# Keeping attention within a sequence: a mask matmul on TensorE, or a multiplication of the exponentials on GpSimd

## The chip, the core and the metric

The kernel runs on one NeuronCore of a Trainium2 chip. The metric is device time in microseconds of one execution, the median of three runs. A core has five engines with a queue of instructions each, executed in order: TensorE (PE, matmuls and transposes; its weight loads are listed as PEld), VectorE (DVE), ScalarE (ACT), GpSimd (POOL) and SyncE (SP, which issues most of the transfers). They meet only at semaphores: an instruction may wait until a semaphore has reached a count, and raises one when it is done.

## The reference

One layer of an audio tower in float32, on 128 sequences of 23 tokens with 512 features:

```python
h = tok(x)                      # norm, 1024x512 projection, norm
xn = layernorm(h)
q = qk_norm(xn @ Wq)            # 16 heads of 128
k = qk_norm(xn @ Wk)            # 4 heads of 128, each used by 4 heads of q
v = xn @ Wv
attn = softmax(q @ k.T / sqrt(128))    # within one sequence of 23 tokens
h = h + (attn @ v) @ Wo
h = h + ffn(layernorm(h))       # shared expert, and 8 routed experts, top 2
```

What matters here: a token attends only to the 23 tokens of its own sequence.

## The kernel before

The program has five stages behind one another: tokenise, attend, route and shared expert, routed experts, combine. The change lies in `attend` (lines 443 to 1030).

**Split numbers.** Most matmuls are done in three passes on pairs of float32r tiles, a high part and a low part: high by high, low by high, high by low. ScalarE writes the high part (a copy that rounds), VectorE the low part (the difference). `products` (L727) issues the three; L730 is its matmul, so most of the stage's matmuls bear that line and are told apart by their tiles.

**Steps.** Tokens are handled in 8 windows of 16 sequences (368 tokens, in tiles of 128, 128 and 112 rows). For each of the 4 key heads and each window there is one unit: project queries, keys and values, normalise and transpose them, attend, and project back with Wo. A unit is spread over two steps of a software pipeline: its front half (projections, norms, transposes) in one step, its rear half (attention, output) in the next, beside the front half of the following unit. There are 33 steps: one with a front half only, 31 with both, one with a rear half only. `steps` writes them for every engine.

**Attention of a unit.** The 16 sequences are taken in 4 groups g of 4 sequences, 92 tokens. A group's scores, for 4 query heads, are one matrix of 92 keys by 368 (4 x 92 queries). They hold all pairs of the 4 sequences, of which only the pairs within one sequence count. Before, the mask takes care of that on TensorE: `scores` (L787) starts with a bf16 matmul of an identity with a 92 x 368 tile of zeros and -16384 (L793), and the three products are added on top in PSUM. The exponential then gives zero outside a sequence. `mask` and `ident_b` are made once by GpSimd at the head of the stage (L596 to L605).

A group then runs through these instructions:
- ScalarE `exponent` (L627): the exponential from PSUM to `e` (L631), then the copy `p_hi` (L636). Both `e` and `p_hi` have two buffers, g % 2.
- VectorE `probs_low` (L905): `p_lo` = `e` - `p_hi` (L907).
- TensorE `attended` (L798): 8 small matmuls with a column of ones to `den_ps` (the softmax sums), then 3 with the values to `o_ps`. It waits for `p_lo`, and for `divide` of the group before, since `o_ps` has one buffer.
- VectorE `reciprocals` (L935), TensorE `spread` (L814, transposes into `den_ps`), ScalarE `take_reciprocals` (L660), VectorE `divide` (L941, L946), ScalarE `out_high`, VectorE `out_low`.

Beside it the front half runs, for four tensors s (query tile 0, keys, query tiles 1 and 2): ScalarE `square` (L638), VectorE `sums` (L910), GpSimd the root (a power of -0.5, L613), VectorE `normalise` (L919), then TensorE `turn` and the two halves of the transposed tile. The roots are all that GpSimd does within a step.

**Order.** Each engine's order within a step is written out by hand: TensorE L839 to L891, VectorE L973 to L1029, ScalarE L685 to L719. On TensorE it is: `scores(0)`, `scores(1)`, `query(0)`, `attended(0)`, `scores(2)`, a part of the keys, `spread(0)`, more keys, `attended(1)`, `scores(3)`, a part of the keys, `spread(1)`, more keys, `attended(2)`, half of `query(1)`, `spread(2)`, the other half, `attended(3)`, and so on to `output(2)`. At the end of a step ScalarE copies and VectorE subtracts a piece of the next head's weights (`aw_hi` L718, `aw_lo` L1029).

Of the kernel before, what the change touches and what calls it, by code (L numbers as in the profile page):

```python
# [433 lines left out]
WCOLS = QW + 2 * HD + DIM  # L434
WPART = WCOLS // 2
EPS_QK = 1e-6
MASKED = -16384.0
BF16 = mybir.dt.bfloat16
TURNS = KV_HEADS * WIN // 2
TURNS_HEAD = WIN // 2  # L440
# [2 lines left out]
def attend(nc, Wq, Wk, Wv, Wo, ident, h_sb, normed_t):  # L443

    with ExitStack() as ctx:
# [23 lines left out]
        p_hi = sb("p_hi", [GT, 2, REP * GT], F32R)  # L469
        p_lo = sb("p_lo", [GT, 2, REP * GT], F32R)  # L470
        o_t = sb("o_t", [P, 2, REP, WT], F32R)
        ident_b = sb("ident_b", [GT, GT], BF16)
        mask = sb("mask", [GT, REP, GT], BF16)
        ones = sb("ones", [GT, 2], F32R)
        rden_col = sb("rden_col", [GT, REP])
        kv_ps = ctx.enter_context(nc.psum_tensor("kv_ps", [P, GPW, 2 * HD], F32))
# [3 lines left out]
        den_ps = ctx.enter_context(nc.psum_tensor("den_ps", [P, DIM], F32))  # L480

        consts = sem("aconsts")
        mask_steps = sem("mask_steps")
        first_in = [sem(f"afirst_in{c}") for c in range(4)]
        w_in = sem("aw_in")
        w_hi_done = sem("aw_hi_done")
# [14 lines left out]

        scores_done = sem("scores_done")
        exp_done = sem("exp_done")
        p_hi_done = sem("p_hi_done")
        p_lo_done = sem("p_lo_done")
        pv_done = sem("pv_done")
# [85 lines left out]
        @block.gpsimd  # L592
        def _(pool):
            pool.memset(minus_half[:], -0.5).then_inc(consts, 1)
            pool.memset(ones[:].bitcast(F32), 1.0).then_inc(consts, 1)
            pool.tensor_copy(ident_b[:], ident[0:GT, 0:GT]).then_inc(consts, 1)  # L596

            pool.memset(mask[:], 0.0).then_inc(mask_steps, 1)
            for j in range(GSEQ):
                part = mask[:, :, j * NPATCH:j * NPATCH + NPATCH]  # L600
                for side, (base, sign) in enumerate(((-j * NPATCH, 1), (j * NPATCH + NPATCH - 1, -1))):
                    pool.wait_ge(mask_steps, 1 + 2 * j + side)
                    pool.affine_select(out=part, in_=part, compare_op=ALU.is_ge, fill=MASKED, base=base,
                                       pattern=[[0, REP], [0, NPATCH]], channel_multiplier=sign)\
                        .then_inc(mask_steps, 1)  # L605
            pool.wait_ge(consts, 3)

            def step(front, rear):
                if front:
                    for s in range(4):  # L610
                        R = GT if s == K else ROWS[TILE_AT[s]]
                        pool.wait_ge(var_ready, 4 * count(front) + s + 1)
                        pool.tensor_tensor(rs[0:R, s, :], var[0:R, s, :], minus_half[0:R, :], ALU.pow)\  # L613
                            .then_inc(rs_ready, 1)
            steps(pool, step)

        @block.scalar
        def _(act):
            for n, (c, half) in enumerate(FIRST_PARTS):
                cols = slice(half * WPART, half * WPART + WPART)  # L620
                act.wait_ge(first_in[n % RAWS], 32 * (n // RAWS + 1))
                act.copy(w_hi[:, 0, c, cols], first_raw[n % RAWS]).then_inc(w_hi_done, 1)

            def step(front, rear):
                f, r = front and count(front), rear and count(rear)

                def exponent(g):  # L627
                    act.wait_ge(scores_done, 4 * r + g + 1)
                    if g >= 2 or not first_step(rear):
                        act.wait_ge(p_lo_done, 4 * r + g - 1)  # L630
                    act.activation(e[:, g % 2, :], turn_ps[0:GT, g % 2, 0:REP * GT], ACT.Exp,  # L631
                                   scale=float(HD) ** -0.5).then_inc(exp_done, 1)
                    if g >= 2 or not first_step(rear):
                        act.wait_ge(pv_done, 4 * r + g - 1)
                    act.wait_ge(exp_done, 4 * r + g + 1)
                    act.copy(p_hi[:, g % 2, :], e[:, g % 2, :]).then_inc(p_hi_done, 1)  # L636

                def square(s):  # L638
                    act.wait_ge(raw_done, 4 * f + s + 1)
                    if s or not first_step(front):  # L640
                        act.wait_ge(summed, 4 * f + s)
                    else:

                        act.wait_ge(w_lo_done, 2 * KC)
                    if s == K:
                        act.activation(squares[0:GT, :].rearrange("p (g d) -> p g d", g=GPW), kv_ps[0:GT, :, 0:HD],
                                       ACT.Square).then_inc(squared, 1)
                    else:
                        j = TILE_AT[s]
                        act.activation(squares[0:ROWS[j], :], proj_ps[0:ROWS[j], j % 2, :], ACT.Square)\  # L650
                            .then_inc(squared, 1)

                def values_high():
                    if rear:
                        act.wait_ge(pv_done, 4 * r + 4)

                    act.wait_ge(normalised, 4 * f + K + 1)
                    act.copy(v[:, 0], kv_ps[0:GT, :, HD:2 * HD]).then_inc(v_hi_done, 1)

                def take_reciprocals(g):  # L660
                    act.wait_ge(rden_spread, 4 * r + g + 1)
                    if g or not first_step(rear):
                        act.wait_ge(o_norm_ready, 4 * r + g)
                    act.copy(rden[:], den_ps[:, 0:REP * GT]).then_inc(rden_taken, 1)

                def out_high(g):
                    act.wait_ge(o_norm_ready, 4 * r + g + 1)
                    if g == 0 and not first_step(rear):
                        act.wait_ge(out_done, TPW * r)
                    act.copy(o_t[:, 0, :, g * GT:g * GT + GT], o_norm[:].rearrange("p (h t) -> p h t", h=REP))\  # L670
                        .then_inc(o_hi_done, 1)

                def turned_high(s):
                    act.wait_ge(turned, 4 * f + s + 1)
                    if rear:
                        act.wait_ge(scores_done, 4 * r + 4)
                    if s == K:
                        act.copy(k_t[:, 0, :], turn_ps[:, s % 2, 0:WT]).then_inc(turned_hi, 1)
                    else:
                        j, R = TILE_AT[s], ROWS[TILE_AT[s]]  # L680
                        act.copy(q_t[:, 0, :, j * P:j * P + R],  # L681
                                 turn_ps[:, s % 2, 0:REP * R].rearrange("p (h t) -> p h t", h=REP))\
                            .then_inc(turned_hi, 1)

                if rear:  # L685
                    exponent(0)
                    exponent(1)
                if front:
                    square(0)
                if rear:  # L690
                    exponent(2)
                    take_reciprocals(0)
                    out_high(0)
                    exponent(3)
                    take_reciprocals(1)
                    out_high(1)
                if front:
                    square(K)
                if rear:
                    take_reciprocals(2)  # L700
                    out_high(2)
                if front:
                    square(2)
                    turned_high(0)
                if rear:
                    take_reciprocals(3)
                    out_high(3)
                if front:
                    square(3)
                    values_high()  # L710
                    for s in range(1, 4):
                        turned_high(s)
                    into, c, cols = next_part(front)
                    act.wait_ge(w_in, 32 * (f + 1))
                    if rear:

                        act.wait_ge(out_done, TPW * (r + 1))
                    act.copy(w_hi[:, bass.ds(into, 1), bass.ds(c, 1), cols].rearrange("p a b n -> p (a b n)"), w_raw[:])\  # L718
                        .then_inc(w_hi_done, 1)  # L719
            steps(act, step)  # L720

        @block.tensor
        def _(pe):
            pe.wait_ge(mask_steps, 1 + 2 * GSEQ)
            pe.wait_ge(consts, 3)

            def products(out, pairs, start, stop):  # L727

# [7 lines left out]
            def step(front, rear):  # L736
# [50 lines left out]
                def scores(g):  # L787
# [2 lines left out]
                    if g >= 2:  # L790
                        pe.wait_ge(exp_done, 4 * r + g - 1)
                    out = turn_ps[0:GT, g % 2, 0:REP * GT]
                    pe.matmul(out, ident_b[:], mask[:].rearrange("p h t -> p (h t)"), start=True, stop=False)  # L793
                    k_hi, k_lo = (k_t[:, k, g * GT:g * GT + GT] for k in range(2))
                    q_hi, q_lo = (q_t[:, k, :, g * GT:g * GT + GT] for k in range(2))
                    products(out, ((k_hi, q_hi), (k_lo, q_hi), (k_hi, q_lo)), False, True).then_inc(scores_done, 1)

                def attended(g):  # L798
                    pe.wait_ge(p_lo_done, 4 * r + g + 1)
# [1214 lines left out]
```

## Time and profile before

| | us |
|---|---|
| median of three runs | 2177.27 |
| lowest and highest | 2175.94, 2178.63 |
| span of the profiled execution | 2175.7 |
| TensorE busy | 1989.5 |
| VectorE busy | 1250.6 |
| ScalarE busy | 900.0 |
| GpSimd busy | 459.3 |

The span runs from the first to the last instruction of the profiled execution. Busy times are sums over the whole span; the page also cuts the span into 40 slices, and TensorE shows a 9 (90% or more) in nearly all of those of attention, which lasts from about 218 to 1328 us. Matmul records overlap, as matmuls are pipelined: what one costs is read from the distance between starts. A wait is put down to the semaphore that came last by the profile.

### The profile page before, as it was taken

To read this page: it belongs to the slowest core of one execution; us is meant where nothing else is said; L and a number is where in the kernel's file an instruction comes from. 1 tells how busy PE (TensorE), PEld (TensorE's weight loads), DVE (VectorE), ACT (ScalarE), POOL (GpSimd) and SP (SyncE) were. 2 spreads that over 40 slices of the span, in tenths; PEclk is the share of its full clock that TensorE was granted. 3 is DMA by queue.
4 is the path that set the end of the run, shared out by engine and by line. 5 is a ranking of instruction groups with operands and counts; after the bars stand their busy time and mean duration, and the time that the engine had idled before them with its cause. 6 is when DMAs were issued, how large, how long until landed. Compare 5 with 4: busy or idle time off the path is not lost. (4 is left out here: it accounts for less than half of the span.)

```text
span 2175.7 us, 37789 instructions
## 1 busy us (share of the span) xinstructions
PE 1989.5 (91%) x12417; PEld 1722.3 (79%) x12417; DVE 1250.6 (57%) x2597; ACT 900.0 (41%) x1694; POOL 459.3 (21%) x804
## 2 busy tenths in 40 slices
PE   5997699999999999999999995999969999999960
PEld 4875588888888888888888875988768998999850
DVE  4997355555555555555555553545256676667635
ACT  2453233333343333333333332422156666666620
POOL 2555111111111111111101102212622111211126
PEclk9998799999999999999999995999979999999985
DMA  4343412111111011111110105562087777777738
GB/s 116 128 144 111 144 35 68 61 41 67 36 66 67 34 67 64 38 67 48 53 67 34 67 6 155 166 204 66 20 251 223 231 227 229 222 232 227 229 98 265
DMA packets 149023, 254.21 MB, mean 117 GB/s; under 512 B 43808, under 2 KB 97184, under 8 KB 143856
## 3 DMA queue, kind: packets, MB, share of 16 engines
q1 hardware_dynamic: 125840, 197.86, 28.7%
q0 software_dynamic: 14496, 40.03, 6.9%
q10 hardware_dynamic: 8640, 15.73, 1.9%
q8 instruction: 25, 0.41, 0.1%
q14 instruction: 22, 0.18, 0.0%
HBM read 201.55 MB, written 52.01 MB: 117 GB/s over the span
## 5 line engine op out<-in xcount | busy, mean ns | idle before, releaser
L613 POOL TENSOR_TENSOR rs<-var,aminus_half 128x4 f32<-128x4 f32 (+2 forms) x128 | 129.1, 1009 | 935.7 <-DVE var L916 935.7
L730 PE MATMUL proj_ps<-aw_hi,hn 128*128 (+2 forms) x768 | 248.9, 406 | 19.4 <-DVE aw_lo L899 16.9
L730 PE MATMUL proj_ps<-aw_hi,o_t 128*128 (+3 forms) x768 | 250.8, 408 | 2.3 <-DVE o_t L951 2.3
L1830 PE MATMUL egu_ps<-ext_hi,ew_hi 128*128 128x256 f32 x840 | 239.0, 285 | 4.0 <-DVE ext_lo L1893 4.0
L1830 PE MATMUL egu_ps<-ext_hi,ew_lo 128*128 128x256 f32 x840 | 235.7, 281 | 0.0
L1830 PE MATMUL egu_ps<-ext_lo,ew_hi 128*128 128x256 f32 x840 | 235.6, 280 | 0.0
L730 PE MATMUL kv_ps<-aw_hi,hn 128*92 (+1 forms) x1024 | 191.9, 285 | 3.9 <-DVE aw_lo L899 3.9
L730 PEld LDWEIGHTS proj_ps<-aw_hi,hn 128*128 128x128 f32 (+1 forms) x768 | 136.7, 187 | 47.1 <-issue 20.7
L1830 PEld LDWEIGHTS egu_ps<-ext_hi,ew_hi 128*128 128x128 f32 x840 | 159.0, 189 | 15.1 <-issue 10.6
L1878 DVE TENSOR_TENSOR ew_lo<-eraw,ew_hi 128x896 fp32r<-128x896 f32 x120 | 130.7, 1089 | 64.5 <-ACT ew_hi L1764 64.5
L730 PEld LDWEIGHTS proj_ps<-aw_hi,o_t 128*128 128x128 f32 (+1 forms) x768 | 134.9, 185 | 33.6 <-DVE o_t L951 2.6
L1830 PEld LDWEIGHTS egu_ps<-ext_hi,ew_lo 128*128 128x128 f32 x840 | 159.2, 190 | 0.0
L1830 PEld LDWEIGHTS egu_ps<-ext_lo,ew_hi 128*128 128x128 f32 x840 | 159.1, 189 | 0.0
L730 PE MATMUL proj_ps<-aw_lo,hn 128*128 (+3 forms) x384 | 152.7, 398 | 0.0
L730 PE MATMUL proj_ps<-aw_lo,o_t 128*128 (+2 forms) x384 | 151.8, 395 | 0.0
L730 PEld LDWEIGHTS kv_ps<-aw_hi,hn 128*92 128x92 f32 x1024 | 143.1, 160 | 5.6 <-DVE aw_lo L899 4.3
L730 PE MATMUL kv_ps<-aw_lo,hn 128*92 (+1 forms) x512 | 144.3, 282 | 0.0
L913 DVE TENSOR_REDUCE ssq<-scratch 128x4 f32<-128x512 f32 (+2 forms) x128 | 87.7, 685 | 75.8 <-ACT scratch L650 52.1
L971 DVE TENSOR_TENSOR h_sb<-proj_ps,h_sb 128x512 f32 (+3 forms) x96 | 66.0, 688 | 112.8 <-PE proj_ps L730 112.8
L681 ACT CAST q_t<-turn_ps 128x512 fp32r<-128x512 f32 (+1 forms) x96 | 54.6, 569 | 183.7 <-PE turn_ps L783 183.6
L1421 PE MATMUL gu_ps<-sxt,sw_hi 128*128 128x368 f32 x448 | 117.7, 337 | 4.3 <-DMA sxt<-normed_t 4.3
L1757 ACT CAST ew_hi<-eraw 128x896 fp32r<-128x896 f32 x120 | 112.6, 939 | 20.0 <-DMA eraw<-in_L_ffn_w 20.0
(216 smaller groups left out, 4804.8 us busy)
## 6 DMA issues: line engine op xcount, KB each, us to landing
hn<-normed_t SPq DMA_DIRECT2D x32, 1472.0 KB, 7.1
eraw<-in_L_ffn_w SPq DMA_DIRECT2D x120, 224.0 KB, 2.9
eraw<-in_L_ffn_w SPq DMA_DIRECT2D x120, 192.0 KB, 3.3
eraw<-in_L_ffn_w SPq DMA_DIRECT2D x90, 256.0 KB, 3.6
routed_out<-y ACTq DMA_DIRECT2D x60, 256.0 KB, 3.3
sxt<-normed_t SPq DMA_DIRECT2D x8, 1472.0 KB, 7.7
normed_t<-ht POOLq DMA_DIRECT2D x16, 512.0 KB, 4.0
normed_t<-fht SPq DMA_DIRECT2D x16, 512.0 KB, 4.1
```

The costliest lines, as they stand in the source:

```text
L613: pool.tensor_tensor(rs[0:R, s, :], var[0:R, s, :], minus_half[0:R, :], ALU.pow)\
L681: act.copy(q_t[:, 0, :, j * P:j * P + R], turn_ps[:, s % 2, 0:REP * R].rearrange("p (h t) -> p h t", h=REP))\
L730: mm = pe.matmul(out, lhs, rhs, start=start and n == 0, stop=stop and n == len(pairs) - 1)
L913: dve.tensor_reduce(ssq[0:R, s, :], squares[0:R, :].rearrange("p (h d) -> p h d", h=REP), AX.X, ALU.add).then_inc(summed, 1)
L971: dve.tensor_tensor(tile, proj_ps[0:R, (j + 1) % 2, :], tile, ALU.add).then_inc(h_added, 1)
L1421: mm = pe.matmul(gu_ps[:, m % 2, k, 0:WT], lhs, rhs, start=c == 0 and q == 0, stop=c == KC - 1 and q == 2)
L1757: act.copy(w13_hi[:, i, c], raw[:, c]).then_inc(w_hi_done, 1)
L1830: mm = pe.matmul(gu_ps[:, m, k, :], lhs, rhs[:, i, c, :], start=c == 0 and q == 0, stop=c == KC - 1 and q == 2)
L1878: dve.tensor_tensor(w13_lo[:, i, c], raw[:, c], w13_hi[:, i, c].bitcast(F32), ALU.subtract)
```

## The change

The scores start with the first product. The exponentials are multiplied in place, on GpSimd, by a float32 tile `same` of ones within a sequence and zeros outside (made at the head of the stage as the mask was). ScalarE's copy to `p_hi` waits for that multiplication and becomes a function of its own, `probs_high`, so that both first exponentials stand ahead of both first copies. GpSimd's roots are put in order with the multiplications: two multiplications, root 0, two multiplications, roots 1 to 3.

```diff
-        ident_b = sb("ident_b", [GT, GT], BF16)
-        mask = sb("mask", [GT, REP, GT], BF16)
+        same = sb("same", [GT, REP, GT])
...
-            pool.tensor_copy(ident_b[:], ident[0:GT, 0:GT]).then_inc(consts, 1)
-
-            pool.memset(mask[:], 0.0).then_inc(mask_steps, 1)
+            pool.memset(same[:], 1.0).then_inc(same_steps, 1)
...
-                    pool.affine_select(out=part, in_=part, compare_op=ALU.is_ge, fill=MASKED, base=base,
+                    pool.affine_select(out=part, in_=part, compare_op=ALU.is_ge, fill=0.0, base=base,
...
             def step(front, rear):
-                if front:
-                    for s in range(4):
-                        R = GT if s == K else ROWS[TILE_AT[s]]
-                        pool.wait_ge(var_ready, 4 * count(front) + s + 1)
-                        pool.tensor_tensor(rs[0:R, s, :], var[0:R, s, :], minus_half[0:R, :], ALU.pow)\
-                            .then_inc(rs_ready, 1)
+                def within(g):
+                    n = 4 * count(rear) + g
+                    pool.wait_ge(exp_done, n + 1)
+                    pool.tensor_tensor(e[:, g % 2, :], e[:, g % 2, :], same[:].rearrange("p h t -> p (h t)"), ALU.mult)\
+                        .then_inc(within_done, 1)
+
+                def root(s):
+                    R = GT if s == K else ROWS[TILE_AT[s]]
+                    pool.wait_ge(var_ready, 4 * count(front) + s + 1)
+                    pool.tensor_tensor(rs[0:R, s, :], var[0:R, s, :], minus_half[0:R, :], ALU.pow)\
+                        .then_inc(rs_ready, 1)
+
+                if rear:
+                    within(0)
+                    within(1)
+                if front:
+                    root(0)
+                if rear:
+                    within(2)
+                    within(3)
+                if front:
+                    for s in range(1, 4):
+                        root(s)
...
+                def probs_high(g):
                     if g >= 2 or not first_step(rear):
                         act.wait_ge(pv_done, 4 * r + g - 1)
-                    act.wait_ge(exp_done, 4 * r + g + 1)
+                    act.wait_ge(within_done, 4 * r + g + 1)
                     act.copy(p_hi[:, g % 2, :], e[:, g % 2, :]).then_inc(p_hi_done, 1)
...
                 if rear:
                     exponent(0)
                     exponent(1)
+                    probs_high(0)
+                    probs_high(1)
                 if front:
                     square(0)
                 if rear:
                     exponent(2)
+                    probs_high(2)
                     take_reciprocals(0)
                     out_high(0)
                     exponent(3)
+                    probs_high(3)
                     take_reciprocals(1)
                     out_high(1)
...
-            pe.wait_ge(mask_steps, 1 + 2 * GSEQ)
-            pe.wait_ge(consts, 3)
+            pe.wait_ge(consts, 2)
...
                     out = turn_ps[0:GT, g % 2, 0:REP * GT]
-                    pe.matmul(out, ident_b[:], mask[:].rearrange("p h t -> p (h t)"), start=True, stop=False)
...
-                    products(out, ((k_hi, q_hi), (k_lo, q_hi), (k_hi, q_lo)), False, True).then_inc(scores_done, 1)
+                    products(out, ((k_hi, q_hi), (k_lo, q_hi), (k_hi, q_lo)), True, True).then_inc(scores_done, 1)
```

## Rows read from the trace of the kernel before

**Rows 1.** The page's first part: busy us (share of the span) and instructions by engine.
```profile
PE 1989.5 (91%) x12417; PEld 1722.3 (79%) x12417; DVE 1250.6 (57%) x2597; ACT 900.0 (41%) x1694; POOL 459.3 (21%) x804
```

**Rows 2.** Table of stretches: window, length, busy us (instructions), granted clock, DMA share, GB/s.
```profile
300.00:700.00 400.00, 397.82 (x2550) 343.38 (x2549) 220.46 (x445) 155.17 (x313) 48.83 (x49) 1.00 0.16 56
```

**Rows 3.** TensorE in order of time, one attention step: start us, us, line, out<-in.
```profile
693.65 0.32 PE L793 MATMUL turn_ps<-mask,ident_b 92*92 92x368 bf16 x1
...
693.68 0.79 PE L730 MATMUL turn_ps<-q_t,k_t 128*92 128x368 f32 x3
...
694.97 0.63 PE L730 MATMUL proj_ps<-aw_hi,hn 128*128 x2
...
697.76 0.17 PE L730 MATMUL den_ps<-ones,p_hi 92*92 92x2 f32 x1
...
698.95 0.32 PE L793 MATMUL turn_ps<-mask,ident_b 92*92 92x368 bf16 x1
...
702.74 0.17 PE L730 MATMUL den_ps<-ones,p_hi 92*92 92x2 f32 x1
...
707.73 0.17 PE L730 MATMUL den_ps<-ones,p_hi 92*92 92x2 f32 x1
...
726.88 0.32 PE L793 MATMUL turn_ps<-mask,ident_b 92*92 92x368 bf16 x1
```

**Rows 4.** ScalarE in order of time, same step.
```profile
694.59 0.47 ACT L631 ACTIVATE e<-turn_ps 92x368 f32<-92x368 f32 x1
...
695.15 0.50 ACT L636 CAST p_hi<-e 92x368 fp32r<-92x368 f32 x1
...
695.56 0.46 ACT L631 ACTIVATE e<-turn_ps 92x368 f32<-92x368 f32 x1
...
697.96 0.60 ACT L650 ACTIVATE scratch<-proj_ps 128x512 f32<-128x512 f32 x1 [1.35 <-PE proj_ps L730]
```

**Rows 5.** VectorE in order of time, same step.
```profile
694.81 0.83 DVE L1029 TENSOR_TENSOR aw_lo<-aw_raw,aw_hi 128x640 f32 x1 [0.16 <-ACT aw_hi L718]
...
695.68 0.54 DVE L907 TENSOR_TENSOR p_lo<-e,p_hi 92x368 fp32r<-92x368 f32 x1
...
698.59 0.69 DVE L913 TENSOR_REDUCE ssq<-scratch 128x4 f32<-128x512 f32 x1 [1.41 <-ACT scratch L650]
...
700.69 0.69 DVE L926 TENSOR_TENSOR normed<-proj_ps,rs 128x512 f32<-128x512 f32 x1 [1.12 <-POOL rs L613]
...
701.30 0.53 DVE L907 TENSOR_TENSOR p_lo<-e,p_hi 92x368 fp32r<-92x368 f32 x1
...
701.75 0.53 DVE L946 TENSOR_TENSOR scratch<-o_ps,scratch 128x368 f32<-128x368 f32 x1
...
706.34 0.53 DVE L946 TENSOR_TENSOR scratch<-o_ps,scratch 128x368 f32<-128x368 f32 x1
```

**Rows 6.** GpSimd: the step's first root, then groups by form (count, busy us, mean ns).
```profile
699.56 1.01 POOL L613 TENSOR_TENSOR rs<-var,aminus_half 128x4 f32<-128x4 f32 x1 [12.75 <-DVE var L916]
...
L203 POOL TENSOR_SCALAR b_wide<-zeros,b_col 128x128 f32<-128x128 f32 x8 | 4.7, 598 | 11.0 <-DMA bias_row<-in_L_tok_b 11.0
...
L214 POOL TENSOR_TENSOR shift<-mv,minus_one 128x1 f32<-128x1 f32 x32 | 6.1, 189 | 0.0
...
L603 POOL TENSOR_SCALAR_AFFINE_SELECT mask<-mask 92x92 bf16<-92x92 bf16 x8 | 2.3, 291 | 1.2
...
L598 POOL MEMSET mask<- 92x368 bf16 x1 | 0.4, 402 | 0.0
```

**Rows 7.** GpSimd and VectorE in order of time, tokenising stage.
```profile
51.40 0.59 POOL L211 TENSOR_TENSOR ve<-mv,eps 128x1 f32<-128x1 f32 x1 [4.41 <-DVE mv L373]
...
51.23 0.70 DVE L406 SCALAR_TENSOR_TENSOR proj<-proj,mv,g_row 128x512 f32<-128x512 f32 x1
```

**Rows 8.** TensorE in order of time, the stage's last step.
```profile
1300.80 0.28 PE L730 MATMUL den_ps<-ones,p_hi 92*92 92x2 f32 x1 [1.65 <-DVE scratch L946]
```

**Rows 9.** The page's groups: the stage's projections on TensorE and their idle time.
```profile
L730 PE MATMUL proj_ps<-aw_hi,hn 128*128 (+2 forms) x768 | 248.9, 406 | 19.4 <-DVE aw_lo L899 16.9
```

More of the change, by code:

```diff
@@ L436 @@
 EPS_QK = 1e-6
-MASKED = -16384.0
 BF16 = mybir.dt.bfloat16
@@ L482, in attend @@
         consts = sem("aconsts")
-        mask_steps = sem("mask_steps")
+        same_steps = sem("same_steps")
         first_in = [sem(f"afirst_in{c}") for c in range(4)]
@@ L503, in attend @@
         exp_done = sem("exp_done")
+        within_done = sem("within_done")
         p_hi_done = sem("p_hi_done")
@@ L595, in _ @@
             pool.memset(ones[:].bitcast(F32), 1.0).then_inc(consts, 1)
-            pool.tensor_copy(ident_b[:], ident[0:GT, 0:GT]).then_inc(consts, 1)
-            pool.memset(mask[:], 0.0).then_inc(mask_steps, 1)
+            pool.memset(same[:], 1.0).then_inc(same_steps, 1)
             for j in range(GSEQ):
-                part = mask[:, :, j * NPATCH:j * NPATCH + NPATCH]
+                part = same[:, :, j * NPATCH:j * NPATCH + NPATCH]
                 for side, (base, sign) in enumerate(((-j * NPATCH, 1), (j * NPATCH + NPATCH - 1, -1))):
-                    pool.wait_ge(mask_steps, 1 + 2 * j + side)
-                    pool.affine_select(out=part, in_=part, compare_op=ALU.is_ge, fill=MASKED, base=base,
+                    pool.wait_ge(same_steps, 1 + 2 * j + side)
+                    pool.affine_select(out=part, in_=part, compare_op=ALU.is_ge, fill=0.0, base=base,
@@ L604, in _ @@
                                        pattern=[[0, REP], [0, NPATCH]], channel_multiplier=sign)\
-                        .then_inc(mask_steps, 1)
-            pool.wait_ge(consts, 3)
+                        .then_inc(same_steps, 1)
+            pool.wait_ge(same_steps, 1 + 2 * GSEQ)
+            pool.wait_ge(consts, 2)
             def step(front, rear):
-                if front:
-                    for s in range(4):
-                        R = GT if s == K else ROWS[TILE_AT[s]]
-                        pool.wait_ge(var_ready, 4 * count(front) + s + 1)
-                        pool.tensor_tensor(rs[0:R, s, :], var[0:R, s, :], minus_half[0:R, :], ALU.pow)\
-                            .then_inc(rs_ready, 1)
+                def within(g):
[11 more added lines that the diff above has]
+                    within(1)
+                if front:
+                    root(0)
[5 more added lines that the diff above has]
+                        root(s)
```

## The prediction

> **What bounds the kernel now.** The page's first part comes first: TensorE (PE) is busy for 91% of the span and no other engine for more than 57% [rows 1]. That is a mean over stages, so the table of stretches is read next: in a 400 us stretch inside the attention stage TensorE is busy for 397.82 us at a granted clock of 1.00 (the upper level, 2.4 GHz), VectorE (DVE) for 55%, ScalarE (ACT) for 39%, GpSimd (POOL) for 12% [rows 2]. Then comes TensorE's own order of time for one step of that stage, from one `scores(0)` to the next: 726.88 - 693.65 = 33.23 us, wall to wall [rows 3]. The stage is bound by what TensorE has queued, and what leaves its queue is a gain only while everything that feeds it stays ahead. How far ahead is read off the other engines' order of time in the same step [rows 4 to 6]. All times below are microseconds after 693.65, the start of `scores(0)`.
>
> **What goes.** Two `scores` groups (mask and three products each) take 694.97 - 693.65 = 1.32 us, 0.66 us each [rows 3]. Its four matmuls stream 368 columns each, so the mask is a quarter of it, 0.165 us, and four of them make 0.66 us in each of the 31 steps with both a front and a rear half, and in the one with a rear half only: 21 us in all if nothing else becomes late. From below: the first product is recorded as starting 0.03 us after the mask, so part of the mask's time may be a start-up that the first product would pay instead; then the gain is 128 x 0.03 = 4 us. From above: the mask's recorded 0.32 us [rows 3] gives 41 us. I take 21. The copy of the identity that leaves GpSimd's preamble, and TensorE's wait for the mask, are worth nothing: TensorE's first matmul of the stage waits 16.9 us for weights, behind which that preamble is hidden [rows 9].
>
> **What comes.** 128 multiplications of 92 x 368 float32 on GpSimd, four a step, between the exponential and the copy to `p_hi`. No such instruction is in the trace. I call its time T. Lower bound: a memset of 92 x 368 (written, nothing read) takes 0.40 us. Upper bound: GpSimd's only wide float32 arithmetic is the 128-column add of L203, 0.598 us; against the 0.189 us of a one-column instruction that is 3.2 ns a column, and 0.189 + 367 x 0.0032 = 1.37 us. Nearer in kind: the affine select over 92 columns, one input read and one output written, takes 0.291 us, that is 0.102 us more than the one-column instruction, or 1.1 ns a column [rows 6]. The multiplication reads two inputs; if its time goes with what it reads, it is 2.2 ns a column and T = 0.189 + 367 x 0.0022 = 1.0 us. I take 1.0 us, between the ends.
>
> The Trainium skill (GPSIMD Engine Reference, Elementwise — side-by-side cycle accounting) speaks against this change: two-input elementwise work is said to be about twice as slow on GpSimd as on VectorE, since both inputs come through one read port, and an addition over 2048 float32 columns is given as 4497 ns. An estimate from that figure, with 0.19 us for one column, is 0.19 + 367 x 0.0021 = 0.96 us, and the sum below would come to 2202 us.
>
> **What hides it, and what does not.** GpSimd has the room (four T is 4 us of 33). The question is the chains on which TensorE waits. Three of its steps hang on probabilities: `attended(0)`, `attended(1)`, `attended(2)`.
>
> First, the start. `exponent(0)` runs at 0.94 to 1.41 behind the weight copy on ScalarE, in both kernels. But VectorE's `aw_lo` subtraction runs at 1.16 to 1.99 [rows 5] and reads two tensors in SBUF. Where GpSimd meets such an instruction it waits: a one-column add that takes 0.19 us alone took 0.59 us and ended at 51.99, 0.06 after VectorE's two-input operation begun at 51.23 ended (51.93) [rows 7]. So the first multiplication gets going at 1.99, and with the second right behind it both are done at 1.99 + 2T = 3.99. `probs_low(0)` reads two SBUF tensors as well and starts behind them: 4.02, plus its 0.54, so `attended(0)` may start at 4.6. TensorE, two masks earlier than before, is there at 0.99 + 2.79 = 3.78 (the query projection takes 697.76 - 694.97 = 2.79). Stall: 0.8 us, or 2T - 1.2.
>
> Second, `attended(1)` needs `divide(0)` done, since both use `o_ps`. Before, that divide ended at 701.75 + 0.53, that is 8.63, and TensorE came at 9.09 [rows 3, 5]. Now the chain is: second multiplication done 3.99; GpSimd to the next engine 0.12 (root done 700.57, normalise 700.69); `probs_high(1)` 4.11; `square(0)`, queued behind it on ScalarE, 0.41 later at 4.52; `sums(0)` 0.63 later at 5.15; the root 0.97 later at 6.12, taking 1.01, to 7.13 [rows 4 to 6]. The third multiplication stands behind that root in GpSimd's queue although its exponentials are ready (`scores(2)` ends at 4.6 + 1.19 + 0.495 = 6.29, the exponential some 0.7 later): 7.13 + T = 8.13. Then 0.12, `probs_high(2)` 8.25, `probs_low(2)` 0.53 later at 8.78, and only behind it on VectorE's queue `divide(0)`, 0.45 later at 9.23, done 9.76 [rows 4, 5]. `attended(1)` starts at 9.8 = 6.8 + 3T. TensorE, with the first stall, gets there at 4.6 + 1.19 + 0.495 + 3.13 = 9.42. Stall 0.4; `attended(1)` is 0.71 later than the 9.09 of before, with three masks already gone.
>
> Third, `attended(2)` needs `divide(1)`, done at 706.34 + 0.53, which is 13.22, against TensorE at 14.08: 0.86 us of cover, of which 0.05 goes to the handoff. The new instruction and its extra handoff put T + 0.11 into that chain: stall T - 0.70 = 0.3 us. `attended(3)` has a multiplication issued together with the third group's work and is not late; the short wait of `spread(3)` stays as it is.
>
> Sum per step: 0.71 + 0.30 - 0.165 (the fourth mask) = 0.845 us, in general 4T - 3.155. 31 steps make 26.2 us. In the last step, which has no front half, nothing covers the chain (TensorE already waits 1.65 us there [rows 8]): 1.6 for the first pair and 0.95 for each of the next two groups, 3.5 us. Together +29.7 us. The span is 2175.7 us; the median of the runs, 2177.3, is 1.6 above it, which I take for what lies around the span. Forecast: 2177.3 + 29.7 = 2207 us.
>
> **Rivals.** *A quick multiplication.* Time turns on T alone, 124 us for each us of it: break-even, the last step counted, is at T = 0.77. At 0.60 `attended(0)` is not held, `attended(1)` is by 0.27 (there `square(0)` is bound by the projection's end), so a step is 0.39 shorter: -12 + 2 = 2167 us. At the lower bound, 0.40, it is 0.59 shorter: 2177 - 18 + 1.5 = 2160 us. For it: memset and select stream well under 1.2 ns a column. Against: none of them reads two inputs. Chance 0.20.
>
> *Balance.* T between 0.70 and 0.82: the masks' 0.66 us are given back almost exactly, 2171 to 2184 us, 2177 in the middle. Chance 0.14.
>
> *A slow multiplication,* as the wide add of L203: T = 1.37, a step 2.3 us longer, 72 + 5, 2254 us. Its input has a column vector to fetch that this multiplication lacks. Chance 0.09. Beside it stands the clock: in the last step the `den_ps` matmul behind a wait of 1.65 us takes 0.28 us [rows 8] where its like took 0.17 [rows 3]. Stalls of 0.8, 0.4 and 0.3 in a step of 34 us are shorter and far apart, so I give a falling clock no case of its own.
>
> **How the numbers follow.** The forecast has T from 0.82 to 1.2: 0.57, with its own range 2184 to 2232. Within 0.2% of 2177 (2173 to 2181.6), about what a measurement of this kernel can tell from no change, lies most of the balance: 0.12. Faster takes the quick case and a little of the balance, 0.22; slower the rest, 0.66. The range leaves out the quick end below T = 0.62 and the slow end beyond T = 1.22: 2168 to 2235.
>
> **What would show it.** On GpSimd, 128 multiplications, the first of each step begun or drawn out until `aw_lo` ends, and a mean near 1.0 us. On TensorE, `den_ps` matmuls idle for about 0.8 us a step on `p_lo` and 0.7 us on the divide (L946); the step 34.1 us long, clock still 1.00. On VectorE, `divide(0)` 1.1 us later in the step. It is wrong if T is under 0.8, or if the multiplication does not wait for `aw_lo`: then both multiplications are done 0.5 us earlier and a step is about 0.5 us cheaper, 15 us in all, still slower than before.

## The result, and the profile after

The changed kernel takes 2212.03 us in the median (2210.08 to 2213.22, 4 runs) against 2177.95 of the kernel before: the ratio is 1.016, with a 95% interval of 1.0146 to 1.0174. It is 34 us slower; 2207 was forecast. The profiled execution has a span of 2208.3 us, 32.6 more than before.

The page's first part, busy us, share of the span and instructions, and its line of the new instruction:

```profile
PE 1985.3 (90%) x12289; PEld 1703.3 (77%) x12289; DVE 1254.8 (57%) x2597; ACT 892.8 (40%) x1694; POOL 599.8 (27%) x931
...
L611 POOL TENSOR_TENSOR e<-e,same 92x368 f32<-92x368 f32 x128 | 139.4, 1098 | 408.2 <-ACT e L647 407.0
```

TensorE has its 128 mask matmuls less (12417 before, [rows 1]), GpSimd 128 multiplications more. GpSimd is still idle for 73% of the span: it is not its load that costs. In the same stretch as [rows 2], TensorE's idle time grew from 2.2 to 14.7 us, at the same granted clock of 1.00 (columns as there):

```profile
300.00:700.00 400.00, 385.33 (x2429) 326.66 (x2428) 216.34 (x434) 148.29 (x304) 96.59 (x92) 1.00 0.15 52
```

Where it is idle is seen in its order of time, two steps behind one another. A step begins with the two `scores` groups (now six products); the `den_ps` rows are `attended(0)`, `(1)` and `(2)`:

```profile
704.15 1.17 PE L751 MATMUL turn_ps<-q_t,k_t 128*92 128x368 f32 x6
...
705.16 0.63 PE L751 MATMUL proj_ps<-aw_hi,hn 128*128 x2
...
708.55 0.21 PE L751 MATMUL den_ps<-ones,p_hi 92*92 92x2 f32 x1 [0.44 <-DVE p_lo L927]
...
713.78 0.21 PE L751 MATMUL den_ps<-ones,p_hi 92*92 92x2 f32 x1 [0.19 <-DVE scratch L966]
...
719.00 0.21 PE L751 MATMUL den_ps<-ones,p_hi 92*92 92x2 f32 x1 [0.18 <-DVE scratch L966]
...
738.18 1.17 PE L751 MATMUL turn_ps<-q_t,k_t 128*92 128x368 f32 x6
...
743.06 0.21 PE L751 MATMUL den_ps<-ones,p_hi 92*92 92x2 f32 x1 [0.92 <-DVE p_lo L927]
...
772.65 1.18 PE L751 MATMUL turn_ps<-q_t,k_t 128*92 128x368 f32 x6
```

Three waits a step that were not there before: `attended(0)` on `p_lo` (L927, before L907), `attended(1)` and `(2)` on the divide (L966, before L946). The idle time in brackets is less than the delay, as the recorded end of a matmul lies some 0.2 us behind the start of what could follow it; so delays are read from starts. `attended(0)` starts 4.40 and 4.88 us after the step's beginning; TensorE could have been there at 3.81, as it is without the multiplications (`a1` below). The steps are 34.03 and 34.47 us long, in turn; before, the two in their place were 33.23 and 33.17. Three steps stand apart, those in which the key head changes: there TensorE waits for new weights ahead of `attended(0)`, which starts some 5.2 us into the step in both kernels, and the step takes 34.27 before and 35.07 now.

GpSimd's queue in the same two steps (the first two multiplications stand in one row):

```profile
705.61 2.30 POOL L611 TENSOR_TENSOR e<-e,same 92x368 f32<-92x368 f32 x2 [8.29 <-ACT e L647]
709.99 1.01 POOL L617 TENSOR_TENSOR rs<-var,aminus_half 128x4 f32<-128x4 f32 x1 [2.08 <-DVE var L936]
711.04 0.98 POOL L611 TENSOR_TENSOR e<-e,same 92x368 f32<-92x368 f32 x1
716.27 0.97 POOL L611 TENSOR_TENSOR e<-e,same 92x368 f32<-92x368 f32 x1 [4.25 <-ACT e L647]
...
739.86 2.56 POOL L611 TENSOR_TENSOR e<-e,same 92x368 f32<-92x368 f32 x2 [8.55 <-ACT e L647]
```

One multiplication takes 0.97 us (T was put at 1.0, [rows 6]). The pair at the step's start takes 2.30 and 2.56 instead of 1.9, because of what VectorE does beside it:

```profile
705.32 0.82 DVE L1049 TENSOR_TENSOR aw_lo<-aw_raw,aw_hi 128x640 f32 x1 [0.16 <-ACT aw_hi L740]
707.61 0.70 DVE L927 TENSOR_TENSOR p_lo<-e,p_hi 92x368 fp32r<-92x368 f32 x1 [1.46 <-ACT p_hi L654]
...
713.10 0.53 DVE L966 TENSOR_TENSOR scratch<-o_ps,scratch 128x368 f32<-128x368 f32 x1
...
718.32 0.53 DVE L966 TENSOR_TENSOR scratch<-o_ps,scratch 128x368 f32<-128x368 f32 x1
...
739.83 0.83 DVE L1049 TENSOR_TENSOR aw_lo<-aw_raw,aw_hi 128x640 f32 x1 [0.64 <-ACT aw_hi L740]
```

`aw_lo` ends at 706.14 and the pair 1.77 us later, at 707.91; in the second step at 740.66 and 742.42, 1.76 later. So the pair's reads wait for `aw_lo`, as in [rows 7]. `p_lo` at 707.61 meets the second multiplication and takes 0.70 us where it took 0.54 [rows 5].

**Where the 32.6 us went.** The weight copies `aw_hi` mark the steps. The first and the last of the 32 are 1036.54 us apart before and 1067.46 after: 30.9 us for 31 intervals. In the last step TensorE comes to the output 25.6 us after that copy, 22.7 before: 2.9. The first copy comes 1.6 us earlier. In sum that is 30.9 + 2.9 - 1.6 = 32.2 of the 32.6, which leaves 0.4 for all the other stages.

### The profile page after: what moved, and what is told of

It reads as the page before. It is cut to its first block and busy times, and to the rows that moved or that the text cites. A ratio compares the mean times of both kernels' runs of the same rounds, so it can differ in the third digit from the quotient of the medians.

```text
span 2208.3 us, 37711 instructions
## 1 busy us (share of the span) xinstructions
PE 1985.3 (90%) x12289; PEld 1703.3 (77%) x12289; DVE 1254.8 (57%) x2597; ACT 892.8 (40%) x1694; POOL 599.8 (27%) x931
## 5 line engine op out<-in xcount | busy, mean ns | idle before, releaser
L611 POOL TENSOR_TENSOR e<-e,same 92x368 f32<-92x368 f32 x128 | 139.4, 1098 | 408.2 <-ACT e L647 407.0
L927 DVE TENSOR_TENSOR p_lo<-e,p_hi 92x368 fp32r<-92x368 f32 x128 | 74.5, 582 | 179.1 <-ACT p_hi L654 179.1
L751 PEld LDWEIGHTS den_ps<-ones,p_hi 92*92 92x92 f32 x512 | 83.5, 163 | 74.8 <-issue 62.3
```

The costliest lines, as they stand in the source:

```text
L611: pool.tensor_tensor(e[:, g % 2, :], e[:, g % 2, :], same[:].rearrange("p h t -> p (h t)"), ALU.mult)\
L751: mm = pe.matmul(out, lhs, rhs, start=start and n == 0, stop=stop and n == len(pairs) - 1)
L927: dve.tensor_tensor(p_lo[:, g % 2, :], e[:, g % 2, :], p_hi[:, g % 2, :].bitcast(F32), ALU.subtract)\
```

## The experiments

The theory: TensorE's masks were worth what they take, 20 us; the time went into three waits, at `attended(0)`, `(1)` and `(2)`, each of them the latency of a multiplication on a chain that had less cover than that. Rivals: the masks were nearly free; the meeting of GpSimd and VectorE at the start of the step is the whole loss; GpSimd's instructions have a fixed price. Every time below is the median, beside 2175.0 to 2176.0 us for the kernel before on the same chip.

**The gain by itself: `a1_no_multiply`.**

```diff
-                if rear:
-                    within(0)
-                    within(1)
...
-                if rear:
-                    within(2)
-                    within(3)
...
-                    act.wait_ge(within_done, 4 * r + g + 1)
+                    act.wait_ge(exp_done, 4 * r + g + 1)
```

> The changed kernel without the four multiplications of a step: the scores are not masked at all, so this leaves out the masking. Theory (the masks' time is TensorE's own, and what was lost came from the multiplication's latency): no wait is left but the short one of spread(3), each step is 4 x 0.155 us shorter than the 33.22 us of before, 32 steps give 20 us: 2158 us. Rival (the mask was nearly free, as the first product pays its start-up instead): 4 to 9 us shorter, 2169 to 2174 us.

Measured: 2155.88 us, ratio 0.9915 (0.9898 to 0.9931), 19.7 us under the kernel before. The masks were worth their full time; the rival falls. So the multiplications cost not 34 but 54 us. This run keeps the new orders of ScalarE and of the roots, so these have no part in the loss. Its TensorE, for comparison with the rows above (`attended(0)` at 3.81, `(1)` 4.82 behind it, `(2)` 4.84 behind that):

```profile
716.17 1.17 PE L745 MATMUL turn_ps<-q_t,k_t 128*92 128x368 f32 x6
...
719.98 0.17 PE L745 MATMUL den_ps<-ones,p_hi 92*92 92x2 f32 x1
...
724.80 0.17 PE L745 MATMUL den_ps<-ones,p_hi 92*92 92x2 f32 x1
...
729.64 0.17 PE L745 MATMUL den_ps<-ones,p_hi 92*92 92x2 f32 x1
```

**Gain and cost together: `a2_mask_kept`.** The changed kernel with the mask matmul ahead of the products again.

```diff
+                    pe.matmul(out, ident_b[:], mask[:].rearrange("p h t -> p (h t)"), start=True, stop=False)
...
-                    products(out, ..., True, True).then_inc(scores_done, 1)
+                    products(out, ..., False, True).then_inc(scores_done, 1)
```

> The changed kernel with the mask matmuls put back, so both are done. Theory (attended(0) and attended(1) are released by the chain through GpSimd, not by TensorE's queue, so TensorE has the masks of scores(0), (1) and (2) for nothing): only the mask of scores(3), ahead of attended(2)'s chain, counts, 0.155 us a step: 2212 + 5 = 2217 us. Rival (gain and cost add up): the 20 us of the masks come back in full: 2232 us.

Measured: 2221.61 us, ratio 1.0216 (1.0199 to 1.0233), some 12 us over the changed kernel's 34. So of the masks' 20 us the changed kernel keeps 12; 5 were expected. Two masks a step count, not one, and the trace shows which was forgotten. In the changed kernel the third multiplication starts at 711.04, right behind the root, but its exponentials come at nearly the same time (first row; the second is the fourth group's):

```profile
710.49 0.47 ACT L647 ACTIVATE e<-turn_ps 92x368 f32<-92x368 f32 x1 [1.50 <-PE turn_ps L751]
...
715.72 0.47 ACT L647 ACTIVATE e<-turn_ps 92x368 f32<-92x368 f32 x1 [1.48 <-PE turn_ps L751]
```

The first ends at 710.96, 0.04 before the root (711.00) and 0.08 before the multiplication. The same 0.08 lies between exponential and multiplication in the fourth group (716.19 and 716.27), where no root is in the way, while behind a root that comes last the multiplication starts 0.04 before the root's recorded end (`b1` below: 705.29 and 705.33). So the exponentials release it in the changed kernel already, by a hair, and a mask ahead of them counts in full: with it `attended(1)` starts 5.38 us behind `attended(0)` instead of 5.23, `attended(2)` 5.38 behind that instead of 5.22. GpSimd in this run waits for the exponentials:

```profile
714.50 1.01 POOL L621 TENSOR_TENSOR rs<-var,aminus_half 128x4 f32<-128x4 f32 x1 [2.15 <-DVE var L941]
715.67 0.98 POOL L615 TENSOR_TENSOR e<-e,same 92x368 f32<-92x368 f32 x1 [0.16 <-ACT e L651]
```

**Half the latency: `a3_half_columns`.** Heads 2 and 3 of a group are not masked.

```diff
-  pool.tensor_tensor(e[:, g % 2, :], e[:, g % 2, :], same[:]...
+  pool.tensor_tensor(e[:, g % 2, 0:2 * GT], e[:, g % 2, 0:2 * GT], same[:, 0:2]...
```

> The multiplication covers 184 of the 368 columns, so two of four heads are not masked. Theory (time goes with the latency T of one multiplication, four-fold per step once it is over the cover): T about 0.58 us, attended(0) late by 0.25 us in the mean of two steps, attended(1) by about 0.1, attended(2) not: a step 0.27 us shorter than before, 2171 us. Rival (a fixed price per GpSimd instruction or per collision on the SBUF port): hardly better than 2212, over 2195 us. A line from 2158 (no multiplication) to 2212 (T = 0.97) would give 2190 us.

Measured: 2172.56 us, ratio 0.9987 (0.9977 to 0.9997). The instruction (shortest, median and longest ns):

```profile
L611 POOL TENSOR_TENSOR e<-e,same x128: 564/582/1247, 256.3 to 1297.3; 92x184 f32<-92x184 f32 x128
```

With 0.58 us instead of 0.97 the loss of 34 us turns into a gain of 3, at the edge of what the runs tell apart: 37 us for 0.39 us of T. There is no fixed price of the instruction that matters, and no straight line from 0, by which this run would have come to 2190: the first part of T falls within the cover.

**Which group costs: `a4_first_pair_only` and `b1_last_pair_only`.** The multiplications of groups 2 and 3, or of 0 and 1, are left out, and `probs_high` of those waits for the exponential.

```diff
-                if rear:
-                    within(2)
-                    within(3)
```

> Only groups 0 and 1 are multiplied, groups 2 and 3 are not masked. Theory (three separate stalls): the one at attended(0) stays, 0.84 us against a TensorE that is 0.31 us earlier; those at attended(1) and attended(2) go. A step is 33.22 - 0.62 + 0.84 = 33.44 us: 2178 + 7 + 1 = 2186 us. Rival (the lock between aw_lo and the first multiplication is the whole loss): 2212 us, as both of the collisions are here.

Measured: 2185.02 us, ratio 1.0048 (1.0032 to 1.0065), 1 us from the theory's figure and 27 from the rival's.

> Only groups 2 and 3 are multiplied, groups 0 and 1 are not masked. Theory (three separate stalls): none at attended(0); the third multiplication stands behind the root in GpSimd's queue and attended(1) is late by 0.57 us, attended(2) by 0.27: a step is 33.22 - 0.62 + 0.84 = 33.44 us, 2186 us. Rival (the lock between VectorE and the first two multiplications is the whole loss): no collision is left, 2158 us.

Measured: 2191.76 us, ratio 1.0073 (1.0056 to 1.009), 6 us more than expected. Against 2155.88 without any, the first pair costs 29 us, the last pair 36, both together 54, less than the sum: where `attended(0)` is not late, `attended(1)` loses 0.63 us behind it (5.45 in this run against 4.82), where it is, 0.4. The first wait gives cover to the second. The rival of the meeting at the step's start alone falls with `b1`: no multiplication runs beside `aw_lo` there. TensorE, VectorE and GpSimd in that run:

```profile
698.72 1.18 PE L750 MATMUL turn_ps<-q_t,k_t 128*92 128x368 f32 x6
...
707.98 0.21 PE L750 MATMUL den_ps<-ones,p_hi 92*92 92x2 f32 x1 [0.47 <-DVE scratch L965]
```

```profile
706.84 0.54 DVE L926 TENSOR_TENSOR p_lo<-e,p_hi 92x368 fp32r<-92x368 f32 x1 [0.70 <-ACT p_hi L653]
707.30 0.53 DVE L965 TENSOR_TENSOR scratch<-o_ps,scratch 128x368 f32<-128x368 f32 x1
```

```profile
704.32 1.01 POOL L616 TENSOR_TENSOR rs<-var,aminus_half 128x4 f32<-128x4 f32 x1 [12.43 <-DVE var L935]
705.29 0.98 POOL L610 TENSOR_TENSOR e<-e,same 92x368 f32<-92x368 f32 x1
```

The chain is there as worked out: root, third multiplication behind it, `p_lo`, and behind that the divide, which ends at 707.83, 0.15 before `attended(1)`. The two waits are 0.63 and 0.34 us where 0.57 and 0.27 were put, which is most of the 6 us.

**The start of the step: `b2_weights_early`.** All four multiplications; the weight copy and subtraction stand between two transposed tiles, where both engines have idle time.

```diff
-                    for s in range(1, 4):
+                    for s in range(1, 3):
                         turned_high(s)
                     into, c, cols = next_part(front)
                     act.wait_ge(w_in, 32 * (f + 1))
-                    if rear:
-                        act.wait_ge(out_done, TPW * (r + 1))
+                    if rear and not first_step(rear):
+                        act.wait_ge(out_done, TPW * r)
                     act.copy(w_hi[...], w_raw[:]).then_inc(w_hi_done, 1)
+                    turned_high(3)
```

On VectorE the subtraction moves from the step's end to between `turned_low(2)` and `add(1)`. The copy waits for the outputs of the step before, as those of its own step are not done at that place.

> All four multiplications; ScalarE's copy aw_hi and VectorE's subtraction aw_lo stand earlier in the step, between the transposed tiles of query 1 and 2, where both engines are idle. Theory: exponent(0) starts 0.3 to 0.5 us earlier, the first multiplication is not held and takes 0.97 us, the stall at attended(0) goes, and attended(1) is late by 0.57, attended(2) by 0.27: a step of 33.44 us, 2186 us. Rival (the latency of the multiplications alone, not where the first one starts): 2205 us and over.

Measured: 2188.09 us, ratio 1.0061 (1.0044 to 1.0077). The pair on GpSimd, and TensorE:

```profile
696.99 1.92 POOL L611 TENSOR_TENSOR e<-e,same 92x368 f32<-92x368 f32 x2 [8.17 <-ACT e L647]
```

```profile
695.66 1.18 PE L751 MATMUL turn_ps<-q_t,k_t 128*92 128x368 f32 x6
...
704.96 0.21 PE L751 MATMUL den_ps<-ones,p_hi 92*92 92x2 f32 x1 [0.37 <-DVE scratch L966]
...
710.18 0.21 PE L751 MATMUL den_ps<-ones,p_hi 92*92 92x2 f32 x1 [0.18 <-DVE scratch L966]
```

The pair takes 1.92 us, twice 0.97, and starts 1.33 us into the step. `attended(0)` starts at 3.89, 0.08 later than in `a1`: nearly all of that wait is gone; the two on the divide stay.

**The divide: `b3_divide_first`.** ScalarE and VectorE take the divide's work ahead of the next group's probabilities.

```diff
-                    probs_high(2)
                     take_reciprocals(0)
+                    probs_high(2)
...
-                    probs_low(2)
                     divide(0)
+                    probs_low(2)
                     out_low(0)
                     reciprocals(1)
-                    probs_low(3)
                     divide(1)
+                    probs_low(3)
```

On ScalarE `probs_high(3)` goes behind `take_reciprocals(1)` in the same way.

> All four multiplications; on ScalarE take_reciprocals(0) and (1) stand ahead of probs_high(2) and (3), on VectorE divide(0) and (1) ahead of probs_low(2) and (3), so attended(1) and (2) do not wait for a multiplication of a later group. Theory: these two stalls go, the one at attended(0) stays: a step of 33.44 us, 2186 us. Rival (attended(1) and (2) are late because TensorE's order behind the first stall is): 2212 us.

Measured: 2184.33 us, ratio 1.004 (1.0025 to 1.0054). The mirror image: TensorE waits on `p_lo` at `attended(0)`, and no more on the divide.

```profile
694.03 1.18 PE L751 MATMUL turn_ps<-q_t,k_t 128*92 128x368 f32 x6
...
698.47 0.21 PE L751 MATMUL den_ps<-ones,p_hi 92*92 92x2 f32 x1 [0.49 <-DVE p_lo L927]
...
727.33 1.18 PE L751 MATMUL turn_ps<-q_t,k_t 128*92 128x368 f32 x6
...
732.21 0.21 PE L751 MATMUL den_ps<-ones,p_hi 92*92 92x2 f32 x1 [0.93 <-DVE p_lo L927]
```

**Both: `b4_both`.** The edits of `b2` and `b3` together.

> All four multiplications, with both moves: weights early and divide first. Theory: no stall is left that the kernel of before had not, the masks' time is all gain: 32.6 us a step, 2158 to 2162 us, faster than both. Rival (the lock or GpSimd's occupancy costs beyond the chains): 2178 us and over.

Measured: 2156.79 us, ratio 0.9916 (0.99 to 0.9933): faster than the kernel before by 18.6 us, and within 1 us of `a1`, which does no multiplication at all. But `a1` has its weights late, and the move alone is worth some 3 us (`c1` below). Step by step the multiplications still cost a little: 32.72 us a step against 32.60 in `a1`, as `attended(0)` starts at 3.90 and not at 3.81. Over 31 steps that is 4 us, where 32.6 a step and nothing left were expected:

```profile
715.92 1.17 PE L751 MATMUL turn_ps<-q_t,k_t 128*92 128x368 f32 x6
...
719.82 0.21 PE L751 MATMUL den_ps<-ones,p_hi 92*92 92x2 f32 x1
```

The same stretch of 400 us as before shows TensorE busy again, with GpSimd doing as much as in the changed kernel:

```profile
300.00:700.00 400.00, 398.63 (x2554) 343.42 (x2554) 226.09 (x452) 158.11 (x318) 96.30 (x98) 1.00 0.16 55
```

**What the early weights give alone: `c1_before_weights_early`.** The edit of `b2` on the kernel before.

> The kernel of before (mask on TensorE, no multiplication) with the weight copy and subtraction moved early in the step, as in b2. It tells how much of b2's and b4's gain is the move itself. Theory (before, the start of exponent(0) had cover at attended(0), so the move is worth nothing within a step; only the longer step at each change of head, about 1 us and three or four of them, gets shorter): 2175 - 4 = 2171 us. Rival (the move gains in every step, whatever the multiplication): 0.5 us a step, 2160 us.

Measured: 2171.95 us, ratio 0.9986 (0.9976 to 0.9995). 3 us, the steps at a change of head: those three take 33.21 us and not 34.27, the others are as long as before. So of the 18.6 us of `b4` some 15 are the masks', of 20, and 3 come from the move.

**Another engine: `c2_multiply_on_vector`.** The changed kernel's order, the multiplications on VectorE.

```diff
+                def within(g):
+                    dve.wait_ge(exp_done, 4 * r + g + 1)
+                    dve.tensor_tensor(e[:, g % 2, :], e[:, g % 2, :], same[:].rearrange("p h t -> p (h t)"), ALU.mult)\
+                        .then_inc(within_done, 1)
...
                 if rear:
+                    within(0)
+                    within(1)
                     probs_low(0)
                     probs_low(1)
```

`within(2)` stands ahead of `normalise(0)`, `within(3)` ahead of `probs_low(3)`.

> The changed kernel with the four multiplications on VectorE, in its queue: the first two ahead of probs_low(0), the third ahead of normalise(0), the fourth ahead of probs_low(3); nothing else is moved. Theory (what decides is the latency of one multiplication on the chains, and VectorE has 45% of idle time): about 0.53 us each like the other 92 x 368 operations of VectorE, attended(0) at 3.7 to 3.9 us, no stall at attended(1) and (2): 32.6 to 32.8 us a step, 2156 to 2162 us, although VectorE gets 68 us more to do. Rival (VectorE's queue is what the steps wait for; another 2 us a step on it delays the norms): 2178 us or more.

Measured: 2168.48 us, ratio 0.9969 (0.9957 to 0.9982). Faster than before, but 6 us short of the expected range. One multiplication takes 0.54 us. In every second step TensorE still waits at `attended(0)`, which starts 4.33 us into the step; in the others it starts at 3.85:

```profile
719.59 1.17 PE L739 MATMUL turn_ps<-q_t,k_t 128*92 128x368 f32 x6
...
723.92 0.21 PE L739 MATMUL den_ps<-ones,p_hi 92*92 92x2 f32 x1 [0.36 <-DVE p_lo L921]
```

It is the step in which `aw_lo` starts late, the same alternation as in the changed kernel. That had its test:

**`c3_vector_weights_early`.** The edits of `c2` and `b2` together.

> c2 (multiplications on VectorE) with the weight copy and subtraction moved early, as in b2. c2 came out at 2168 us where 2156 to 2162 were expected; in every second step its TensorE still waits at attended(0) for 0.36 us and more, where aw_lo starts 0.48 us later than in the other. Theory (that later aw_lo, which the working was blind to, is what c2 lost): with aw_lo out of the way no step waits, 32.6 us a step, and the change of head gains 3 us as in c1: 2153 us. Rival (VectorE's fuller queue holds the steps up elsewhere): c2's 2168 less the 3 us of c1, 2165 us.

Measured: 2153.05 us, ratio 0.9902 (0.9886 to 0.9919), the fastest of all, 23 us under the kernel before on the same chip. The late `aw_lo` was what `c2` lost; VectorE's fuller queue holds nothing up. A step takes 32.60 us, as in `a1`: a multiplication of 0.54 us lies within every cover and costs nothing.

## Why the prediction was right, and where it was not

The direction, the place and the size came out: 34 us slower against 30 forecast, inside the range and inside the forecast's own range. By its steps:

- *What goes.* 0.66 us a step and 21 us in all were put on the masks; without them and with no multiplication a step is 0.6 shorter (33.2 to 32.6) and the kernel gains 19.7 us. That a part of it is lost in the new waits was in the sum, as positions were added and not gains and costs; `a2` shows that part to be 8 us.
- *T.* 1.0 us, measured 0.97 at 368 columns and 0.58 at 184: 2.1 ns a column and 0.19 for the rest. The argument from one input to two gave 2.2 and 0.19. The trace agrees with the estimate of 0.96 us from the Trainium skill (GPSIMD Engine Reference, Elementwise — side-by-side cycle accounting).
- *The meeting with `aw_lo`.* Seen, in both steps; the pair ends 1.77 us after `aw_lo`, 2.0 were put. If the multiplication did not wait there, 15 us were to be saved; `b2`, where it does not, loses 21 us less than the changed kernel, 3 of them the move's own.
- *The stall at `attended(0)`.* 0.8 was put. It is 0.6 in one step and 1.1 in the next, 0.83 in the mean. The mean is right by luck. In the kind of step that the working read, `attended(0)` starts at 4.40 and not at 4.6: the pair ends 0.23 earlier than put and `p_lo` 0.40 behind it, not 0.57, while the handoff to TensorE takes 0.24 (`p_lo` ends at 708.31, `attended(0)` starts at 708.55), not 0.04. But the working read one step of the trace of before, and the steps come in two kinds. The row of the next step there, which was not looked at, shows it:

```profile
728.53 0.83 DVE L1029 TENSOR_TENSOR aw_lo<-aw_raw,aw_hi 128x640 f32 x1 [0.64 <-ACT aw_hi L718]
```

That is 1.65 us after its step's beginning (726.88), where the step of [rows 5] had 1.16. Before, the cover at `attended(0)` hid the difference, and TensorE's steps of both kinds were of one length; as soon as `aw_lo` is on the chain it costs 0.44 us in every second step, 7 us in all. With `aw_lo` out of the way the two kinds are alike (`b2`: 33.7 us each). This is the term that was missed; it is more than the 4 us that the forecast lacks, and smaller misses the other way make up for the rest. Why `aw_lo` starts later in every second step (ScalarE's copy 0.2 later, the subtraction another 0.27 behind it) was not settled.
- *The stall at `attended(1)`.* 0.4 was put; `attended(1)` starts 5.23 us behind `attended(0)`, 4.82 in `a1`: 0.4. The size is right, one link of the path is not: the prediction has the third multiplication wait for the root, with its exponentials ready 0.14 us before (6.99 and 7.13). They come 0.04 before the root's end, and it is they that release the multiplication (`a2`). At the root's place the chain would cost the same to within 0.1 us, so the forecast did not suffer; the expectation of `a2` did, by 5 us. In `b1` and `b2`, where `attended(0)` is not or hardly late, the root comes last as worked out.
- *The stall at `attended(2)`.* 0.3 was put; it starts 5.22 us behind `attended(1)`, 4.84 in `a1`: 0.38. The term that was mis-sized is the handoff from VectorE to TensorE: the divide ends at 718.85 and `attended(2)` starts at 719.00, 0.15 us; 0.05 was put. The same 0.15 lies between the divide's end (713.63) and `attended(1)` (713.78).
- *The last step.* 3.5 put, 2.9 measured. The start of the stage, put at nothing, was 1.6 us earlier; no run here says why. It differs from trace to trace: the first step with attention starts at 254.5 to 258.1 us in all of them, at 258.1 and 257.1 in the two whose heads of the stage are the same (the kernel before and `c1`).
- *The sum.* 0.845 us a step was put, 30.9 / 31 = 1.0 measured. The first kind of step came out at 34.03 us where 34.1 were forecast, by the misses above that cancel, the second kind at 34.47. A quick multiplication would have been a gain, as the rival had it, but a small one: at 0.58 us, where 2167 were worked out for 0.60, `a3` shows 2173. The second kind of step is missing there too.

## What to carry to other kernels

Work taken off the engine that sets the pace is a gain only if what replaces it fits into the cover of every chain that this engine waits on: write down, for each wait, when it is released and when the engine comes, and compare the new latency with the difference. An engine's share of busy time says nothing about that; here GpSimd went from 21% to 27% and cost 54 us, and the same work on the same engine cost some 4 us once two orders were changed (`b4`). Look at two steps behind one another, not one, before a cover is taken as the same in all.

## What the runs showed of the hardware

A two-input float32 multiplication on GpSimd takes 0.97 us for 92 x 368, on VectorE 0.54. GpSimd's reads wait for a VectorE instruction that reads two SBUF tensors: a pair takes 2.30 or 2.56 us beside `aw_lo` and 1.92 away from it (`b2`). In the other direction `p_lo`, begun inside the second multiplication, took 0.70 us instead of 0.54 and ended 0.40 us after it: held back by 0.16 us, and let go before the multiplication's recorded end, where the prediction put it behind that end. Both directions agree with a rule of the Trainium skill (SBUF — State Buffer, Who interferes with whom), by which a VectorE instruction with two SBUF inputs and a GpSimd instruction that reads SBUF shut each other out, and the one that begins first goes first.

And TensorE's granted clock stayed at 1.00 (300 to 700 us) through waits of 0.4 to 0.9 us in each step. In the last step of the kernel before, where TensorE waits 1.41 us ahead of `attended(0)` and 1.65 ahead of `attended(1)`, it was 0.50 (the lower level, 1.2 GHz) from 1298.5 to 1304 us, so the 0.28 us matmul of [rows 8] did run at a fallen clock, as the prediction took it.
